# Maxima split as columns before they are turned, and GpSimd scales the attention outputs

## The chip, the cores and the metric

The kernel runs on one core of one Trainium2 chip. The metric is the device time of one execution in microseconds, and the median of several runs is what is compared. The core has five engines that run their own instruction streams and meet only at semaphores: TensorE (PE, matmuls), VectorE (DVE), ScalarE (ACT), GpSimd (POOL) and SyncE (SP, which here issues DMAs). Each engine works through its stream in order; an instruction that waits holds up all behind it on its engine.

## What is computed

The reference normalizes x (4 x 512 tokens of 256 features), and adds to it an attention over each of 4 sequences and a feed-forward part with 8 experts of which each token takes two, beside a shared one.

```
xn = _layernorm(x)
x = x + attention(xn) + ffn(xn)

# attention, with 8 heads of 8 features, and 4 queries for each key head
scores = jnp.einsum('bsqhd,bthd->bqhst', qh, kh) * scale
probs = jax.nn.softmax(scores, axis=-1)
a_dot = jnp.einsum('bqhst,bthd->bsqhd', probs, vh)
a_mem = sigma_q @ memory / (sigma_q @ memory_norm)
out = a_dot * (1.0 - w) + a_mem * w
```

The change touches only `probs` (the maximum that is taken off before the exponential) and the scaling of `a_dot` by its denominator and by `1 - w`.

## The kernel before

The program runs in stages: normalization and projections, the shared feed-forward part for half of the tokens with the routing, the attention, the experts, and the shared part for the other half. The change lies in the attention, from about 146 to 520 us of the profile.

**Steps.** The attention has 32 steps (`STEPS`), one for each of 4 sequences and 8 heads. Two steps, an even and an odd one, are a pair: their outputs share one PSUM bank and are taken out together. The first four and the last four steps are written out, the others run in loops of four (`blk`). In the names, `i` is the step and `s` is `i` modulo 4; every buffer indexed with `s % 2` or `a` alternates from step to step.

**Scores.** A step has 16 score matmuls (L1398, 128 keys by 512 queries, bf16 parts), in four quarters `t` of four; two of them form a tile `v` (0 to 7). A score goes to one of three PSUM banks that are used in turn (`RING`, 18 turns in a step: 16 scores, the transposed maxima at turn `MAX_AT`, the transposed outputs at `OUT_AT`), and ACT takes its exponential (L718, `u` = 0 to 15). Behind each quarter TensorE multiplies the exponentials of the quarter before with the values (`weighted_values`, L1345), eight matmuls in the trace; the last quarter of a step is done in the first quarter of the next.

**Maxima.** The softmax needs the maximum of each query over the keys, and has it two steps ahead: beside the scores of step i, TensorE computes the scores of step i + 2 with queries on the partitions (`max_scores`, L1251, the hidden matmuls) into four other banks, and VectorE reduces them (L980) to `smax`, 128 queries by 16 columns (8 tiles of two halves). The second tile of a step waits until VectorE has done the last maximum of the step before.

**From the maximum to the scores.** In quarter 0 of step i TensorE turns the maxima of step i + 1 (`transpose_max`, L1303, an fp32 transposition to 16 rows by 128). ACT negates them (`negate_max`, L671) between exponentials 3 and 4. GpSimd splits each into three bf16 parts whose sum is the fp32 value (`split_m`, L520 to L526, four operations that each wait for the one before). SP then issues six DMAs (`m_rows`, L407, one for each half and part), which put the parts as three more rows under the stacked queries `q_st`; the keys have ones there, so the score matmul itself takes off the maximum. The first score of step i + 1 waits for those DMAs (`m_loaded`).

**Orders that matter.** GpSimd does, for step i: `stage_v` (L512, which copies the head's values and must wait until TensorE is done with the values of step i - 2), then `split_m`, then in steps 1 to 7 four or five indirect DMAs that scatter rows to the experts (L503), then in odd steps `add_o` (L534, adds a pair's outputs to `acc`). Before the loop it adds eight blocks of memory outputs (L546) between the split of step 0 and that of step 1; VectorE makes them with two operations each (L1021). SP issues the loads of the stacks for step i + 3 between two `m_rows`. ACT issues the loads of the experts' weights, 1.5 MB each, behind the exponentials of steps 0 to 3 and, for the last four, ahead of those of steps 28 to 30.

**Outputs.** In each even step ACT copies the outputs of the pair before from PSUM (L677), TensorE turns them in quarter 2 (`transpose_o`, L1334), ACT copies that (L682), and VectorE, ahead of its last maximum of the step, takes the reciprocals of the denominators (`finish_o`, L1049, 32 columns) and multiplies the 256 output columns by them and by `mixw[:, 3:4]`, which is 1 - w (L1051).

Of the kernel before, what the change touches and what calls it, by code (L numbers as in the profile page):

```python
# [19 lines left out]
BF16 = mybir.dt.bfloat16  # L20
# [17 lines left out]
def build(nc, x, wqT, wkT, wvT, memory, memory_norm, memory_weight, router_w, w1, w2, w_gate, w_up, w_down, out):  # L38
# [38 lines left out]
    with ExitStack() as ctx:  # L77
# [52 lines left out]
        negm = sb("negm", [16, 2, P])  # L130
        negr = sb("negr", [16, 2, P])
        m_parts = sb("m_parts", [16, 2, 3, P], BF16)
# [76 lines left out]
        ident_ready = sem("ident_ready")  # L209
        consts_ready = sem("consts_ready")  # L210
# [56 lines left out]
        rden_ready = sem("rden_ready")  # L267
        o_ready = sem("o_ready")
# [76 lines left out]
        def _(sp):  # L345
# [56 lines left out]
            def m_rows(i, s):  # L402
                sp.wait_ge(m_ready, i + 1)
                for half in range(2):
                    for c in range(3):
                        row = HALF * half + R + c
                        sp.dma_start(q_st[s % 4][row:row + 1, :, :].rearrange("o g s -> o (g s)"),  # L407
                                     m_parts[8 * half:8 * half + 8, s % 2, c, :]).then_inc(m_loaded[s % 2], 16)
# [62 lines left out]
        def _(pool):  # L471
            count = [0]

            def link(ins):
# [7 lines left out]
                               base=0, pattern=[[-1, P]], channel_multiplier=1).then_inc(ident_ready, 1)  # L482
            pool.memset(router[:, :, :], 0.0).then_inc(router_zero, 1)
# [31 lines left out]
            def split_m(i, s, pairs):  # L515

                a = s % 2
                pool.wait_ge(negm_ready, i + 1)
                wait(pool, m_loaded[a], pairs * 96)
                pool.tensor_tensor(m_parts[:, a, 0, :], negm[:, a, :], zeros[0:16, 0:P], ALU.subtract).then_inc(m_hi, 1)  # L520
                pool.wait_ge(m_hi, i + 1)
                pool.tensor_tensor(negr[:, a, :], negm[:, a, :], m_parts[:, a, 0, :], ALU.subtract).then_inc(m_res, 1)
                pool.wait_ge(m_res, i + 1)
                pool.tensor_tensor(m_parts[:, a, 1, :], negr[:, a, :], zeros[0:16, 0:P], ALU.subtract).then_inc(m_mid, 1)
                pool.wait_ge(m_mid, i + 1)
                pool.tensor_tensor(m_parts[:, a, 2, :], negr[:, a, :], m_parts[:, a, 1, :], ALU.subtract)\  # L526
                    .then_inc(m_ready, 1)

            def add_o(pair, a, b, h):

                pool.wait_ge(o_ready, pair + 1)
                place = acc[:, bass.ds(b * ST, ST), :].rearrange("p t (g c) -> p t g c", g=G)[
                    :, :, :, bass.ds(h * DH, 2 * DH)]
                pool.tensor_tensor(place, place,  # L534
                                   otmp[:, a, :, :].rearrange("p (t g two) d -> p t g (two d)", t=ST, g=G),
                                   ALU.add).then_inc(o_added, 1)

            stage_v(0, 0, 0, 0)
            split_m(0, 0, 0)

# [14 lines left out]
            def steps(blk, b, h0, first=False):  # L556
                for s in range(4):
                    i = blk * 4 + s
                    if not (first and s == 0):
                        stage_v(i, b, h0 + s, s)  # L560
                        split_m(i, s, blk * 2 + s // 2)
                    if isinstance(i, int) and 1 <= i < 8:
                        scatter(*SCATTERS[i])
                    if s == 1 and not first:
                        add_o(blk * 2 - 1, 1, b if h0 == 4 else b - 1, (h0 - 2) % H)
                    if s == 3:
                        add_o(blk * 2, 0, b, h0)
# [22 lines left out]
        def _(act):  # L590
# [77 lines left out]
            def negate_max(i, s):  # L668
                act.wait_ge(maxT_in_psum, i + 1)
                wait(act, m_ready, i - 1)  # L670
                act.activation(negm[:, s % 2, :], ps[0:16, RING[MAX_AT % 3], 0:P], ACT.Copy, scale=-1.0)\  # L671
                   .then_inc(negm_ready, 1)
# [28 lines left out]
            def exps(blk, s, first=False, last=False):  # L701
                i = blk * 4 + s
                for u in range(16):
                    t, g = divmod(u, G)
                    if u == 4 and not last:
                        negate_max(i + 1, s + 1)
# [20 lines left out]
            negate_max(0, 0)  # L727
# [91 lines left out]
        def _(dve):  # L819
# [155 lines left out]
            def maxima(i, s, v, bank):  # L975

                dve.wait_ge(a_ready, i * 8 + (v + 1))
                if v == 0:
                    wait(dve, maxT_in_psum, i - 1)
# [64 lines left out]
            def finish_o(pair, a):  # L1044
# [6 lines left out]
                dve.scalar_tensor_tensor(otmp[:, a, :, :], o[:, :, 0:DH], mixw[:, 3:4],  # L1051
                                         rden[:, a, :].unsqueeze(2).to_broadcast([P, 32, DH]), ALU.mult, ALU.mult)\
                   .then_inc(o_ready, 1)
# [106 lines left out]
        def _(pe):  # L1160
            pe.wait_ge(ident_ready, 1)

# [137 lines left out]
            def transpose_max(i, s):  # L1300
                pe.wait_ge(max_done, i * 8 + 8)
                bank_free(i - 1, MAX_AT)
                pe.transpose(ps[0:16, RING[MAX_AT % 3], 0:P], smax[:, s % 2, :], ident[:, :])\  # L1303
# [74 lines left out]
            def step(blk, s, first=False, ahead=True, last=False):  # L1378
                i = blk * 4 + s
                pair = blk * 2 + s // 2  # L1380
                pe.wait_ge(m_loaded[s % 2], blk * 192 + 96 * (s // 2 + 1))
                for t in range(ST):
# [21 lines left out]
                    if t == MAX_AT // G - 1 and not last:  # L1404
                        transpose_max(i + 1, s + 1)
# [5 lines left out]
                    elif not first:  # L1411
                        weighted_values(i - 1, s + 3, ST - 1)

# [109 lines left out]
```

## Time and profile before

| | |
|---|---|
| Median of three runs | 819.31 us (809.73 to 820.09) |
| Profiled execution | 819.6 us, span 817.8 us |
| PE busy | 711.9 us (87%) |
| DVE busy | 586.4 us (72%) |
| ACT busy | 482.2 us (59%) |
| POOL busy | 150.6 us (18%) |
| Mean granted clock of TensorE | 0.985 |
| Attention steps 0 to 6, 146.49 to 241.79 | 95.3 us |
| Attention steps 7 to 27, 241.79 to 475.74 | 233.95 us |

The profile is one execution on the chip. Its span runs from the first to the last instruction, and all times within it count from the span's start. Engines are named as above; PEld is the loading of weights into TensorE, SPq and ACTq are the DMA-issuing parts of SP and ACT.
### The profile page before, as it was taken

Reading aid. Unit: us, or ns where it says so; the run is one execution under the profiler, and the core shown is the slowest. Engines: PE = TensorE matmul, PEld = TensorE weight load, DVE = VectorE, ACT = ScalarE, POOL = GpSimd, SP = SyncE. Lnnn points to the kernel's source line nnn. Section 1 sums busy time; section 2 is a strip of 40 time slices with the busy share of each in tenths; the row PEclk is TensorE's granted clock in tenths of the full one; section 3 lists DMA queues with packets and bytes.
Section 4 is the critical chain, followed back from the end, with each engine's and each line's share of the span. In section 5 each row is a group of like instructions: output and inputs, shape, how many; then the busy total and the mean of one; then the engine's idle time right before and its main releaser. Section 6 shows DMA issues by size and latency. Waiting matters only on the chain.

```text
span 817.8 us, 14331 instructions
## 1 busy us (share of the span) xinstructions
PE 711.9 (87%) x3976; PEld 371.2 (45%) x3977; DVE 586.4 (72%) x800; ACT 482.2 (59%) x886; POOL 150.6 (18%) x265
## 2 busy tenths in 40 slices
PE   4999999667788888888888888889999999998997
PEld 2455445211122221122122211368777778777887
DVE  4375688657688888888988884376677676675764
ACT  2473401456678878778877778655556555555422
POOL 1000001746452122211222212000000000003750
PEclk9999999879799999999999999999999999999999
DMA  9637000435320011111011163041111111113431
GB/s 318 212 103 282 30 0 16 139 126 191 100 82 28 19 30 30 30 30 30 16 29 30 43 219 108 13 137 51 50 39 51 51 38 51 46 38 111 123 104 51
DMA packets 51295, 65.36 MB, mean 80 GB/s; under 512 B 9512, under 2 KB 44224, under 8 KB 51264
## 3 DMA queue, kind: packets, MB, share of 16 engines
q1 hardware_dynamic: 40192, 40.85, 15.7%
q10 hardware_dynamic: 8000, 15.73, 5.9%
q0 software_dynamic: 3072, 8.39, 3.3%
q8 instruction: 16, 0.26, 0.1%
q14 instruction: 15, 0.12, 0.1%
HBM read 40.15 MB, written 24.38 MB: 79 GB/s over the span
## 4 chain that ended last, share of the span: by engine, by line
PE 58%; issue 13%; ACT 10%; DVE 7%; POOL 4%; DMA 3%; SPq 3%; DVEq 2%; ACTq 1%; POOLq 0%
PE ps L1374 10%; PE ps L1345 9%; PE ps L1226 7%; ACT att L718 6%; PE ps L1398 6%; PE ps L1476 5%; PE ps L1444 5%; DVE smax L980 4%; PE ps L1218 3%; PE ps L1491 3%; ACT att_r L698 2%; DMA att<-m_parts 2%; SPq L407 2%; PE ps L1251 2%; PE ps L1186 2%
## 5 line engine op out<-in xcount | busy, mean ns | idle before, releaser
L980 DVE TENSOR_REDUCE smax<-ps 128x2 f32<-128x1024 f32 x256 | 302.4, 1221 | 64.5 <-PE ps L1251 62.3
L718 ACT ACTIVATE att<-ps 128x512 f32<-128x512 f32 x512 | 267.7, 602 | 102.0 <-PE ps L1398 100.8
L1398 PE MATMUL ps<-att 51*128 51x512 bf16 x512 | 163.0, 390 | 63.9 <-ACT att L718 23.4
L1251 PE MATMUL ps<-att 48*128 48x512 bf16 x512 | 160.7, 391 | 1.4 <-DVE smax L980 1.4
L1398 PEld LDWEIGHTS ps<-att 51*128 51x128 bf16 x512 | 40.1, 94 | 254.4 <-DVE smax L980 104.0
L1345 PE MATMUL ps<-att,v_head 128*32 128x512 f32 x1024 | 139.2, 616 | 1.6 <-ACT o_sb L677 0.6
L1037 DVE TENSOR_TENSOR att_r<-big,att_r 128x1024 fp32r<-128x1024 f32 x76 | 89.8, 1222 | 60.4 <-ACT att_r L698 60.4
L1374 PE MATMUL ps<-att_r 128*128 128x512 f32 x456 | 115.8, 403 | 15.3 <-DVE att_r L1041 13.6
L1374 PEld LDWEIGHTS ps<-att_r 128*128 128x128 f32 x456 | 84.1, 188 | 39.5 <-issue 19.6
L698 ACT ACTIVATE att_r<-big 128x1024 fp32r x74 | 74.4, 1053 | 19.6 <-issue 17.6
L584 POOL DMA_INDIRECT xn<-slot_y,slot x32 | 33.8, 1056 | 229.1 <-DMA slot_y<-xn 219.6
L1444 PE MATMUL ps<-big,xn 128*128 x312 | 73.7, 380 | 0.0
L1226 PE MATMUL ps<-xnT,att 128*128 128x512 f32 x128 | 59.4, 601 | 1.5 <-DVE o_sb L963 0.9
L1444 PEld LDWEIGHTS ps<-big,xn 128*128 128x128 f32 x312 | 56.3, 190 | 6.2
L1476 PE MATMUL ps<-split 128*128 128x512 f32 x192 | 46.6, 392 | 2.3 <-ACT split L771 2.1
L781 ACT ACTIVATE xn<-ps 128x256 f32<-128x256 f32 x39 | 15.0, 384 | 53.6 <-PE ps L1444 53.6
L1251 PEld LDWEIGHTS ps<-att 48*128 48x128 bf16 x512 | 39.2, 94 | 12.0 <-issue 12.0
L512 POOL COPY v_head<-v_all 128x32 f32 (+1 forms) x32 | 6.8, 214 | 201.5 <-PE ps L1345 163.7
L1476 PEld LDWEIGHTS ps<-split 128*128 128x128 f32 x192 | 35.0, 188 | 9.9 <-ACT split L771 2.5
L1226 PEld LDWEIGHTS ps<-xnT,att 128*128 128x128 f32 x128 | 23.3, 190 | 25.5 <-issue 22.7
L1345 PEld LDWEIGHTS ps<-att,v_head 128*32 128x32 f32 x1024 | 20.4, 109 | 28.2 <-issue 17.2
L503 POOL DMA_INDIRECT slot_x<-xn,slot x32 | 31.5, 983 | 8.8 <-issue 8.8
(162 smaller groups left out, 711.2 us busy)
## 6 DMA issues: line engine op xcount, KB each, us to landing
big<-w ACTq DMA_DIRECT2D x8, 1024.0 KB, 5.6
q_stacks<-big SPq DMA_DIRECT2D x12, 512.0 KB
att<-q_stacks SPq DMA_DIRECT2D x64, 96.0 KB, 2.1
slot_x<-zeros SPq DMA_DIRECT2D x1, 4992.0 KB, 17.2
e_x<-slot_x SPq DMA_DIRECT2D x39, 128.0 KB, 2.0
slot_y<-xn SPq DMA_DIRECT2D x39, 128.0 KB, 1.7
big<-w ACTq DMA_DIRECT2D x8, 512.0 KB, 8.1
att<-k_stacks SPq DMA_DIRECT2D x64, 48.0 KB, 2.0
```

Source lines behind the costliest of these rows:

```text
L584: pool.indirect_dma_start(out=gath[:, n % 2, 2 * c + k, :], out_offset=None, in_=slot_y, in_offset=bass.IndirectOffsetOnAxis(ap=slot[:, w: ...
L698: act.activation(e_w_hi[a][:, k, :], w1_sb[:, bass.ds(e, 1), k, :].rearrange("p o n -> p (o n)"), ACT.Copy).then_inc(ew_hi_ready, 1)
L718: act.activation(probs[:, t % 2, g, :], ps[:, RING[turn_of(u) % 3], :], ACT.Exp, scale=SCALE)\
L980: dve.reduce_max(smax[:, s % 2, :].rearrange("p (half v) -> p half v", half=2)[:, :, v], ps[:, bank:bank + 2, :], X_AXIS).then_inc(max_don ...
L1037: dve.tensor_tensor(e_w_lo[a][:, k, :], w, e_w_hi[a][:, k, :], ALU.subtract).then_inc(ew_lo_ready, 1)
L1226: last = pe.matmul(ps[:, bank, :], w[:, k, P * f:P * (f + 1)], xnT[:, k, 512 * n:512 * (n + 1)], start=k == 0, stop=k == KD - 1)
L1251: return pe.matmul(ps[:, bank + half, :], q_st[s][rows, g, P * st:P * (st + 1)], k_st[s][rows, :], start=True, stop=True)
L1345: last = pe.matmul(ps[32 * g:32 * (g + 1), 6, :], v_head[:, s % 2, t, :], probs[:, t % 2, g, :], start=s % 2 == 0 and t == 0, stop=s % 2 = ...
L1374: last = pe.matmul(ps[:, 4 * a + n, :], xs[a][:, k, :], ws[a][:, k, F * n:F * (n + 1)], start=count == 0 and k == 0, stop=count == 2 and k ...
L1398: pe.matmul(ps[:, RING[turn % 3], :], k_st[s][rows, P * t:P * (t + 1)], q_st[s][rows, g, :], start=True, stop=True).then_inc(scores_ready, 1)
L1444: last = pe.matmul(ps[:, 6 + a, 0:D], e_hT[:, a, k, :], w, start=k == 0, stop=k == F // P - 1)
L1476: last = pe.matmul(ps[:, 2 * w + m % 2, :], weights[:, part:part + P], xs[:, k, tokens], start=count == 0 and k == 0, stop=count == 2 and ...
```

## The change

The maxima are split before they are turned, not after. GpSimd's `split_max` takes the 128 x 16 maxima apart into three bf16 parts, 128 x 48, still as columns; TensorE turns all 48 columns with one bf16 matmul against a bf16 identity (`eye`, a copy made by GpSimd at the start); ACT negates 48 rows at once, straight to bf16; SP issues two DMAs of 24 rows in the place of six of 8. GpSimd has no part between the transposition and the DMAs any more. `split_max(i)` stands ahead of `stage_v` in GpSimd's stream and waits for the maxima of step i. The transposition stands behind the weighted values of quarter 0 and waits for the split. VectorE may overwrite `smax` when the split has read it, where before it waited for the transposition.

For the outputs, VectorE takes the reciprocals and multiplies these 32 columns by 1 - w; GpSimd does the multiplication of the 256 columns, ahead of the addition that it did before.

```
             def m_rows(i, s):
-                sp.wait_ge(m_ready, i + 1)
+                sp.wait_ge(negm_ready, i + 1)
                 for half in range(2):
-                    for c in range(3):
-                        row = HALF * half + R + c
-                        sp.dma_start(q_st[s % 4][row:row + 1, :, :].rearrange("o g s -> o (g s)"),
-                                     m_parts[8 * half:8 * half + 8, s % 2, c, :]).then_inc(m_loaded[s % 2], 16)
+                    first = HALF * half + R
+                    sp.dma_start(q_st[s % 4][first:first + 3, :, :].rearrange("c g n -> c (g n)"),
+                                 neg_parts[24 * half:24 * half + 24, s % 2, :]).then_inc(m_loaded[s % 2], 16)
...
+            pool.wait_ge(ident_ready, 1)
+            pool.tensor_copy(eye[:, :], ident[:, :]).then_inc(eye_ready, 1)
...
-            def split_m(i, s, pairs):
+            def split_max(i, s):
...
-                pool.wait_ge(negm_ready, i + 1)
-                wait(pool, m_loaded[a], pairs * 96)
-                pool.tensor_tensor(m_parts[:, a, 0, :], negm[:, a, :], zeros[0:16, 0:P], ALU.subtract).then_inc(m_hi, 1)
+                pool.wait_ge(max_done, i * 8 + 8)
+                wait(pool, maxT_in_psum, i - 1)
+                pool.tensor_tensor(hi, whole, nothing, ALU.subtract).then_inc(m_hi, 1)
                 pool.wait_ge(m_hi, i + 1)
-                pool.tensor_tensor(negr[:, a, :], negm[:, a, :], m_parts[:, a, 0, :], ALU.subtract).then_inc(m_res, 1)
+                pool.tensor_tensor(rest, whole, hi, ALU.subtract).then_inc(m_res, 1)
...
             def add_o(pair, a, b, h):
 
+                pool.wait_ge(rden_scaled, pair + 1)
+                pool.tensor_tensor(otmp[:, a, :, :], oT_sb[:, a, :, 0:DH],
+                                   rden[:, a, :].unsqueeze(2).to_broadcast([P, 32, DH]), ALU.mult).then_inc(o_ready, 1)
                 pool.wait_ge(o_ready, pair + 1)
...
+            split_max(0, 0)
             stage_v(0, 0, 0, 0)
-            split_m(0, 0, 0)
...
                     if not (first and s == 0):
+                        split_max(i, s)
                         stage_v(i, b, h0 + s, s)
-                        split_m(i, s, blk * 2 + s // 2)
...
-                wait(act, m_ready, i - 1)
-                act.activation(negm[:, s % 2, :], ps[0:16, RING[MAX_AT % 3], 0:P], ACT.Copy, scale=-1.0)\
+                wait(act, m_loaded[s % 2], pairs * 32)
+                act.activation(neg_parts[:, s % 2, :], ps[0:48, RING[MAX_AT % 3], 0:P], ACT.Copy, scale=-1.0)\
...
-                    wait(dve, maxT_in_psum, i - 1)
+                    wait(dve, m_ready, i - 1)
...
-                dve.scalar_tensor_tensor(otmp[:, a, :, :], o[:, :, 0:DH], mixw[:, 3:4],
-                                         rden[:, a, :].unsqueeze(2).to_broadcast([P, 32, DH]), ALU.mult, ALU.mult)\
-                   .then_inc(o_ready, 1)
+                dve.tensor_scalar_mul(rden[:, a, :], rden[:, a, :], mixw[:, 3:4]).then_inc(rden_scaled, 1)
...
-                pe.wait_ge(max_done, i * 8 + 8)
+                pe.wait_ge(m_ready, i + 1)
                 bank_free(i - 1, MAX_AT)
-                pe.transpose(ps[0:16, RING[MAX_AT % 3], 0:P], smax[:, s % 2, :], ident[:, :])\
+                pe.matmul(ps[0:48, RING[MAX_AT % 3], 0:P], max_parts[:, s % 2, :], eye[:, :], start=True, stop=True)\
...
-                    if t == MAX_AT // G - 1 and not last:
-                        transpose_max(i + 1, s + 1)
...
                     elif not first:
                         weighted_values(i - 1, s + 3, ST - 1)
+                    if t == MAX_AT // G - 1 and not last:
+                        transpose_max(i + 1, s + 1)
```

TensorE's stream around quarter 0 of step 2, before the change (L1398 is the last score of the quarter, L1251 its hidden matmul, L1303 the transposition of the maxima, L1345 the weighted values):

```order
L1398 MATMUL ps<-att 128x512
L1251 MATMUL ps<-att 128x512
L1303 MATMUL ps<-ident,smax 16x128
L1345 MATMUL ps<-att,v_head 32x512 x4
L1398 MATMUL ps<-att 128x512
```

And the same place with the change, where the lines are ten further down (L1408 the score, L1261 the hidden matmul, L1355 the weighted values, L1313 the transposition):

```order
L1408 MATMUL ps<-att 128x512
L1261 MATMUL ps<-att 128x512
L1355 MATMUL ps<-att,v_head 32x512 x4
L1313 MATMUL ps<-eye,max_parts 48x128
L1408 MATMUL ps<-att 128x512
```

The transposition moved from ahead of the weighted values to behind them, and it stands right ahead of the first score of quarter 1 in TensorE's stream.

GpSimd's stream for step 3, before the change: the copy of the values, the four operations of the split, the scatter, the addition of a pair's outputs.

```order
L512 COPY v_head<-v_all 128x4x8
L520 TENSOR_TENSOR m_parts<-negm,zeros 16x128
L522 TENSOR_TENSOR negr<-negm,m_parts 16x128
L524 TENSOR_TENSOR m_parts<-negr,zeros 16x128
L526 TENSOR_TENSOR m_parts<-negr,m_parts 16x128
L503 DMA slot_x<-xn,slot 4992x256 x5
L534 TENSOR_TENSOR acc<-acc,otmp 128x16x16
```

With the change, for the same step: the four operations of the split on columns, then the copy, the scatter, the multiplication and the addition.

```order
L529 TENSOR_TENSOR max_parts<-smax,zeros 128x2x8
L531 TENSOR_TENSOR max_rest<-smax,max_parts 128x16
L533 TENSOR_TENSOR max_parts<-max_rest,zeros 128x2x8
L535 TENSOR_TENSOR max_parts<-max_rest,max_parts 128x2x8
L517 COPY v_head<-v_all 128x4x8
L508 DMA slot_x<-xn,slot 4992x256 x5
L540 TENSOR_TENSOR otmp<-oT_sb,rden 128x256
L545 TENSOR_TENSOR acc<-acc,otmp 128x16x16
```

The split moved ahead of the copy of the values, and one operation was added ahead of the addition, so that the split of the next step stands behind two operations in odd steps.

## Rows read from the trace of the kernel before

**Rows 1.** Windows by stretch: stretch, length, busy of engines (instructions), granted clock, DMA share, GB/s.

```profile
core 0: us, PE busy (x) PEld busy (x) DVE busy (x) ACT busy (x) POOL busy (x), PEclk, DMA share, GB/s
146.49:156.06 9.57, 8.41 (x57) 1.93 (x57) 9.48 (x10) 8.32 (x17) 8.48 (x12) 1.00 0.14 40
156.06:161.46 5.40, 0.01 (x3) 0.01 (x2) 0.58 (x1) 0.04 (x1) 2.56 (x3) 0.73 0.94 305
161.46:177.92 16.46, 10.73 (x66) 2.18 (x67) 9.43 (x8) 8.37 (x17) 6.76 (x10) 0.81 0.51 163
...
241.79:475.74 233.95, 198.10 (x1409) 47.37 (x1405) 205.77 (x190) 185.29 (x378) 48.36 (x116) 1.00 0.10 29
```

**Rows 2.** Timeline of step 0: start, duration, engine, line, operation, count, idle before.

```profile
138.25 0.88 DVE L1021 SCALAR_TENSOR_TENSOR big<-ps,mixw,mden 128x256 f32<-128x256 f32 x2
...
140.73 9.83 POOL L546 TENSOR_TENSOR acc<-acc,big 128x512 f32<-128x512 f32 x8
...
148.13 0.27 PE L1303 MATMUL ps<-ident,smax 128*16 128x128 f32 x1 [0.19 <-ACT att L718]
...
148.55 0.37 PE L1398 MATMUL ps<-att 51*128 51x512 bf16 x1
```

**Rows 3.** Chain of waits before step 2: start, duration, what.

```profile
165.63 0.21 POOL v_head L512
165.84 0.42 POOL m_parts L520
...
167.36 0.43 POOL m_parts L526
...
167.80 0.66 SPq L407
...
171.18 6.69 DMA att<-m_parts
```

**Rows 4.** Waits from 130 to 250 us: us in total, times, longest.

```profile
PE ps L1398 <- DMA att<-m_parts: 16.8, 4, 5.8
```

**Rows 5.** Chain of waits at the seam from step 8 to step 9.

```profile
264.21 1.23 DVE smax L980
...
265.58 0.37 PE ps L1398
265.95 0.22 PE ps L1251 x2
...
266.19 0.21 PE ps L1303
266.40 0.99 PE ps L1345 x8
```

**Rows 6.** Timeline of steps 8 and 9 and the start of step 10.

```profile
254.15 0.39 PE L1251 MATMUL ps<-att 48*128 48x512 bf16 x1
254.63 0.09 PEld L1303 LDWEIGHTS ps<-ident,smax 128*16 128x16 f32 x1 [0.39 <-ACT att L718]
254.63 0.28 PE L1303 MATMUL ps<-ident,smax 128*16 128x128 f32 x1
...
263.81 0.48 DVE L1051 SCALAR_TENSOR_TENSOR otmp<-oT_sb,mixw,rden 128x256 f32<-128x256 f32 x1
...
269.81 4.07 SPq L407 DMA_DIRECT2D att<-m_parts  x6
...
273.66 1.06 PE L1345 MATMUL ps<-att,v_head 128*32 128x512 f32 x8
...
275.26 0.38 PE L1398 MATMUL ps<-att 51*128 51x512 bf16 x1 [0.53 <-DVE smax L980]
```

**Rows 7.** Groups by line and shape: busy us, mean ns, idle before and releaser.

```profile
L522 POOL TENSOR_TENSOR negr<-negm,m_parts 16x128 f32<-16x128 f32 x32 | 13.4, 417 | 2.5
...
L534 POOL TENSOR_TENSOR acc<-acc,otmp 128x256 f32 x12 | 8.6, 719 | 73.4 <-DVE otmp L1051 73.4
L512 POOL COPY v_head<-v_all 128x32 f32 x24 | 5.1, 214 | 132.2 <-PE ps L1345 132.2
...
L934 DVE TENSOR_SCALAR expert<-expert_f 128x39 int32<-128x39 f32 x1 | 0.2, 184 | 0.0
```

**Rows 8.** A DMA of m_parts that meets nothing (chain), and the start of step 29 (timeline).

```profile
496.96 1.70 DMA att<-m_parts
...
488.25 0.39 PE L1398 MATMUL ps<-att 51*128 51x512 bf16 x1 [0.70 <-DMA att<-m_parts]
```

## What the change will do to the time

> **What bounds the kernel now.** I read the granted clock and the busy times by stretch first, then the stretches where the clock was low. [rows 1] cut the attention stage at the first score matmuls of steps 0 (146.49), 1 (161.46), 2 (177.92), 7 (241.79) and 28 (475.74). From step 7 to step 28 the stage is even: 233.95 us for 21 steps, 11.14 us a step or 22.28 a pair. Steps 0 to 6 took 95.30 us, 13.6 a step, although nothing is computed there that the later steps do not compute; the excess is 17.3 us. In step 0 the work itself took 9.57 us (146.49 to 156.06). Then TensorE did nothing for 5.40 us, and the granted clock of that gap and of the step behind it was 0.73 and 0.81: it went to its lower level, 1.2 GHz, because TensorE had stood still.
>
> What it stood still for is in the waits: the scores of a step waited four times in this region for rows of m_parts, 16.8 us together [rows 4]. The chain before step 2 shows how those rows come to be late [rows 3]. GpSimd first copies v_head (165.63), which had to wait for TensorE, then does four operations of the split until 167.79, then SP issues six DMAs one by one from 167.80, the last at 171.18, and that one lands 6.69 us later. So 12.3 us lie between the start of stage_v and the first score.
>
> In the even stretch another chain closes. At the seam from an even to an odd step it runs VectorE's last maximum, score, hidden-maximum matmuls, transposition 0.21, weighted values 0.99, next score [rows 5]: TensorE's transposition stands on it. At the seam from an odd to an even step the weighted values end at 274.72 (273.66 + 1.06), but the next score starts at 275.26 [rows 6]. The profile puts that 0.53 down to a maximum that ended in the same instant. I read it otherwise: SP's six DMAs run to 273.88, the last begins near 273.24, and where such a DMA meets nothing it lands 1.70 us after its issue begins [rows 8], which gives 274.94, with 0.3 us left for the sequencer. The rows of m are just late in every even step, also where the stage looks even.
>
> **The change, part by part.** *Steps 0 to 7.* The split moves ahead of stage_v and needs only the maxima, which are ready a step earlier, so the order at the seam is transposition, negation, two DMAs. In step 0 this costs something first. GpSimd's eight additions start at 140.73 now, behind the split of step 0, and take 9.83 us [rows 2]; with that split long done, they start when VectorE has delivered the first block at 139.13 (138.25 + 0.88) and end at 148.96. Only then comes the split of step 1. Its four operations have 16 elements per partition. Operations of two inputs cost 0.417 at 128 elements, 0.719 at 256 and 1.23 at 512 (9.83 over eight) [rows 2, 7], some 0.0021 us an element, so by the slope 0.417 - 112 x 0.0021 = 0.18; the copy of 32 elements took 0.214 [rows 7]. I take 0.22, with 0.42 as the upper end (were the number of partitions, 128 and not 16, to count as much as the elements). Four, with 0.08 between dependent ones, are 1.1 to 1.2 us: ready at 150.2. TensorE asks for it at 148.13, and the score behind the transposition, at 148.55 now, comes at about 150.4: 1.9 lost. Step 0 then ends at 156.06 + 1.9 = 158.0.
>
> The rows of step 1 leave ACT near 151, SP needs 2 x 0.68 = 1.4 us (a sixth of the 4.07 in [rows 6] each), and 1.1 us after the issue ends they have landed, before 154: step 1 starts at 158.0 and not at 161.46. From then on the transposition stands some 2.8 us into a step (266.88 below, in a step that starts near 241.79 + 2 x 11.14 = 264.07), negation and hops take 0.6, and the two DMAs are issued 3.4 to 4.7 us into it; even with the worst landing seen (6.69 from the start of the last issue, which is at 4.05) they are there after 10.7 us, about the step's length. With six steps of 10.7 (below) step 7 starts at 158.0 + 64.2 = 222.2. I add 1.0 us for one landing that is late or for a low clock behind the new gap in step 0. Against 241.79 that is **18.6 us less** (bounds: 20.5 with steps of 10.5 and no such loss; 9 if half of the late landings stay).
>
> *A pair of the even stretch.* First, the split (2.0 us, 165.84 to 167.79 in [rows 3]) and four issues (2.7) leave the way of the rows of m, against a transposition 0.7 later; so they come some 4 us earlier, and the 0.54 (275.26 - 274.72) of the even step goes; what is late next there is VectorE's last maximum, which only the second tile waits for. Second, the transposition. In the even step the hidden matmul ends at 254.54 and weighted values could start, but the transposition waits for a bank until 254.63 and ends at 254.91 [rows 6]; in the odd step it takes 0.21 [rows 5]. Behind the weighted values it is one bf16 matmul of 128 columns. Two bf16 matmuls of four times the columns add 0.22 to the chain [rows 5], a quarter of which is 0.06; I take that, with 0.28 as the upper end: 0.37 - 0.06 = 0.31 gained in the even and 0.15 in the odd step. Negation keeps its place in ACT and its 128 columns; it fits between two exponentials. Third, VectorE scales 32 elements and not 256: 0.48 becomes 0.18 (184 ns for 39 elements [rows 7]), and the last maximum, now at 264.21 [rows 5], starts 0.30 earlier. Its upper end is the 0.48 of now.
>
> Against this stands GpSimd, which multiplies before it adds, with the next split queued behind. The scaled reciprocal is there at 264.0; GpSimd needs 0.25 to start, 0.72 for the product (I take the row of the same 256 elements [rows 7]; bounds 0.48, as VectorE took [rows 6], and 1.23), 0.08, 0.72 for the sum and 1.2 for the split: 266.95. TensorE then wants it at 265.58 - 0.30 + 0.61 + 0.99 = 266.88, so it waits 0.1 to 0.15. In even steps no sum stands ahead, and the split ends 0.8 us before it is wanted. A pair gains 0.54 + 0.31 + 0.15 + 0.30 - 0.15 = 1.15. Other paths run close behind (maxima follow each other at 1.2 us in the odd step already), so I take 0.9: steps of 10.7, and over the 10.5 pairs from step 7 to 28 **9.5 us less** (0 to 12).
>
> GpSimd made 256 products in one operation at 0.719 against VectorE's 0.48, 1.5 times as long [rows 6, 7]. The Trainium skill (GPSIMD Engine Reference, Performance versus the Vector engine) says that two-input elementwise work is about twice as slow there and belongs on VectorE; that rule speaks against moving the product. By it the product takes 0.97, the odd step waits 0.25 longer, and the sum over 13 pairs would be 3 us higher.
>
> *The end.* Step 28 takes 12.51 us (475.74 to 488.25), 0.70 of it a wait for m_parts at its end [rows 8] after two weight loads were put ahead; I count 11.0, so 1.5 less, and 0.4 for the same wait of step 29: **1.9 less**. Copying eye (at most 0.42, again 128 elements) lies behind the loading of x; the wait of the maxima for the split instead of the transposition is met a step before it is asked. Both count nothing.
>
> **Sum.** 18.6 + 9.5 + 1.9 = 30.0. The profiled execution took 819.6 us (span 817.8), close to the median of 819.31, so 789.6; I say **790**. One of the three runs took 809.73: how late the landings are varies, and with it the loss, but not the time after it is gone.
>
> **The rivals.** (A) Rows of m still land late beside the weight loads, or the gap in step 0 brings the low clock with it and the next seams too: half of the early gain, 799. For it: 6.69 us for a DMA of 2 KB [rows 3]. Against it: the issues move away from the end of a step, where the loads begin. (B) The split costs 0.42 an operation: 2.0 us instead of 1.2, TensorE waits 0.8 more in each odd step and 0.05 in an even one, the pair gains 0.3 at most, and the gap of step 0 grows by 0.8: 819.6 - 16 - 0.3 x 10.5 - 1 = 799 to 801. (C) The same place, slower: were an operation of the split as dear as the 0.719 of [rows 7], it takes 3.2 us, 2.0 too late in odd and 1.3 in even steps; a pair loses 3.3 - 1.15 = 2.1, sixteen pairs 34, and the early gain of some 16 doesn't cover it: 838. It decides from about 0.6 us an operation. Against it: the four durations fall on one line by elements. (D) The change does not do what it says in the even steps, because the 0.53 was the maximum and not the rows of m: 0.54 more a pair, 5.7 in all, 795; inside my range.
>
> **Chances.** Forecast with D, 783 to 797: 0.60. Better: 0.06. A: 0.15. B: 0.13. C or another loss: 0.06. The range of 8 in 10 goes from 780 (all upper gains, and 5 us of early loss more than I see) to 804 (A and B, and half of both at once). Two per cent, about what a measurement of this kernel tells from no change, is 802.9: faster 0.76 (forecast, better, two thirds of A and a third of B), within 0.18, slower 0.06.
>
> **What would show it.** Right: the first scores of step 1 near 158 and step 7 near 222; no wait of a score for rows of m before step 28; clock 1.00 from step 1 on; pairs of 21.4; four split operations near 0.22 and a product near 0.72. Wrong: TensorE waiting for GpSimd's split at the transposition by more than 0.3 a step; DMA waits at the scores of steps 2 to 5; pairs of 22.3 with maxima back to back.

## The result, and the profile after

The changed kernel takes 790.68 us (median of four runs, 788.21 to 791.61) against 817.8 (four runs, 809.73 to 820.09): a ratio of 0.9681, with an interval of 0.9609 to 0.9753. It is faster, by 27.1 us. The profiled execution took 790.88 us with a span of 789.1, where that of before took 819.6 and 817.8.

Cut at the first scores of the same steps, the two spans compare so:

| stretch | before | after | difference | forecast |
|---|---|---|---|---|
| ahead of step 0 | 146.49 | 147.79 | +1.30 | 0 |
| step 0 to step 7 | 95.30 | 76.12 | -19.18 | -18.6 |
| step 7 to step 28 | 233.95 | 222.67 | -11.28 | -9.5 |
| step 28 to step 31 | 34.06 | 33.15 | -0.91 | -1.9 |
| from step 31 on | 308.03 | 309.41 | +1.38 | 0 |
| sum | 817.8 | 789.1 | -28.7 | -30.0 |

The windows of the kernel after, with the columns of [rows 1]. The first row is step 0, the second steps 1 to 6, the third steps 7 to 27, the last step 28 and the three behind it:

```profile
core 0: us, PE busy (x) PEld busy (x) DVE busy (x) ACT busy (x) POOL busy (x), PEclk, DMA share, GB/s
147.79:161.06 13.27, 10.40 (x59) 2.05 (x59) 9.48 (x10) 8.44 (x17) 8.70 (x13) 0.74 0.14 50
161.06:223.91 62.85, 57.02 (x407) 13.56 (x404) 57.42 (x55) 53.71 (x109) 35.46 (x61) 1.00 0.59 187
223.91:446.58 222.67, 200.35 (x1410) 47.75 (x1407) 202.51 (x189) 188.04 (x378) 37.10 (x127) 1.00 0.11 30
446.58:491.00 44.42, 37.52 (x237) 9.43 (x233) 24.27 (x25) 33.84 (x69) 5.93 (x19) 1.00 0.46 153
```

From step 1 to the end of the attention the granted clock is 1.00, and steps 1 to 6 take 10.5 us each, as long as the later ones (222.67 / 21 = 10.6). The excess of the early steps is gone but for step 0, which took 13.27 us at 0.74. Between step 0 and step 28 no score waits for rows of m any more; [rows 4] had 16.8 us in four waits.

Step 0 itself, from the timeline after (start, duration, operation, idle time before):

```profile
143.02 7.39 POOL L557 TENSOR_TENSOR acc<-acc,big 128x512 f32<-128x512 f32 x6
...
150.49 0.22 POOL L529 TENSOR_TENSOR max_parts<-smax,zeros 128x16 bf16<-128x16 f32 x1
...
151.38 0.21 POOL L535 TENSOR_TENSOR max_parts<-max_rest,max_parts 128x16 bf16<-128x16 f32 x1
...
151.65 0.30 PE L1313 MATMUL ps<-eye,max_parts 128*48 128x128 bf16 x1 [2.40 <-POOL max_parts L535]
151.88 0.10 PEld L1408 LDWEIGHTS ps<-att 51*128 51x128 bf16 x1
...
152.28 1.48 SPq L410 DMA_DIRECT2D att<-neg_parts  x2
...
161.06 0.39 PE L1408 MATMUL ps<-att 51*128 51x512 bf16 x1
```

The split of step 1 stands behind the additions (143.02 + 7.39 = 150.41), and TensorE waits 2.40 us for it. The mean clock of 0.74 says how much of the step ran at 1.2 GHz: 13.27 x (1 - 0.74) = 3.45, which is some 6.9 us at half speed; in the trace they begin at 151.15, inside that gap.

The chain of waits at a seam from an even to an odd step, here from step 10 to step 11 (266.37), which answers to [rows 5]:

```profile
266.10 0.05 DVE rden L1062
...
266.28 1.20 DVE smax L991
...
267.62 0.37 PE ps L1408
...
268.23 1.00 PE ps L1355 x8
269.22 0.17 PE ps L1313
269.39 0.37 PE ps L1408
```

It has the members of before in their new order. The transposition takes 0.17 of the chain where it took 0.21.

The groups by line and shape (busy us, mean ns, idle before and its releaser), which answer to [rows 7]:

```profile
L540 POOL TENSOR_TENSOR otmp<-oT_sb,rden 128x256 f32<-128x256 f32 x16 | 10.0, 626 | 120.3 <-DVE rden L1062 120.3
...
L1313 PE MATMUL ps<-eye,max_parts 128*48 128x128 bf16 x32 | 7.6, 238 | 2.4 <-POOL max_parts L535 2.4
L529 POOL TENSOR_TENSOR max_parts<-smax,zeros 128x16 bf16<-128x16 f32 x32 | 7.1, 221 | 216.3 <-DVE smax L991 216.3
...
L1062 DVE TENSOR_SCALAR rden<-rden,mixw 128x32 f32<-128x32 f32 x16 | 3.9, 241 | 0.6
```

An operation of the split takes 0.221 us. TensorE's idle time ahead of the transposition is the 2.4 us of step 0 and nothing else.

### The profile page after: what moved, and what is told of

The parts are those of the page before. It is cut to its first block, busy times and chain, and to the rows that moved or that the text cites. A ratio compares the mean times of both kernels' runs of the same rounds, so it can differ in the third digit from the quotient of the medians.

```text
span 789.1 us, 14228 instructions
## 1 busy us (share of the span) xinstructions
PE 713.8 (90%) x3976; PEld 373.1 (47%) x3977; DVE 582.3 (74%) x800; ACT 486.8 (62%) x886; POOL 132.3 (17%) x282
## 4 chain that ended last, share of the span: by engine, by line
PE 66%; ACT 11%; issue 10%; DVE 7%; DVEq 2%; POOL 1%; ACTq 1%; DMA 1%; SPq 1%; POOLq 0%
PE ps L1355 13%; PE ps L1384 11%; PE ps L1408 9%; ACT att L729 8%; PE ps L1236 7%; PE ps L1486 6%; PE ps L1454 5%; DVE smax L991 4%; PE ps L1228 3%; PE ps L1501 3%; ACT att_r L709 2%; PE ps L1196 2%; PE ps L1261 2%; PE ps L1344 1%; DVEq L1041 1%
## 5 line engine op out<-in xcount | busy, mean ns | idle before, releaser
L1408 PE MATMUL ps<-att 51*128 51x512 bf16 x512 | 166.4, 386 | 32.9 <-ACT att L729 16.3
L1261 PE MATMUL ps<-att 48*128 48x512 bf16 x512 | 164.0, 387 | 1.4 <-DVE smax L991 1.4
L1355 PE MATMUL ps<-att,v_head 128*32 128x512 f32 x1024 | 137.5, 609 | 1.7 <-ACT o_sb L688 0.6
L1408 PEld LDWEIGHTS ps<-att 51*128 51x128 bf16 x512 | 39.7, 93 | 202.2 <-ACT att L729 95.9
L1486 PE MATMUL ps<-split 128*128 128x512 f32 x192 | 48.2, 402 | 2.3 <-ACT split L782 2.1
L1261 PEld LDWEIGHTS ps<-att 48*128 48x128 bf16 x512 | 38.7, 93 | 12.0 <-issue 12.0
L529 POOL TENSOR_TENSOR max_parts<-smax,zeros 128x16 bf16<-128x16 f32 x32 | 7.1, 221 | 216.3 <-DVE smax L991 216.3
L1355 PEld LDWEIGHTS ps<-att,v_head 128*32 128x32 f32 x1024 | 20.3, 108 | 32.7 <-issue 19.9
```

The costliest lines, as they stand in the source:

```text
L1261: return pe.matmul(ps[:, bank + half, :], q_st[s][rows, g, P * st:P * (st + 1)], k_st[s][rows, :], start=True, stop=True)
L1355: last = pe.matmul(ps[32 * g:32 * (g + 1), 6, :], v_head[:, s % 2, t, :], probs[:, t % 2, g, :], start=s % 2 == 0 and t == 0, stop=s % 2 = ...
L1408: pe.matmul(ps[:, RING[turn % 3], :], k_st[s][rows, P * t:P * (t + 1)], q_st[s][rows, g, :], start=True, stop=True).then_inc(scores_ready, 1)
L1486: last = pe.matmul(ps[:, 2 * w + m % 2, :], weights[:, part:part + P], xs[:, k, tokens], start=count == 0 and k == 0, stop=count == 2 and ...
```

## The experiments

The pair below is the mean of an even and an odd step over steps 8 to 27; the length of a step runs from its first score to that of the next, so a wait for rows ahead of an even step counts in the odd one. Before has 22.28 (11.10 + 11.17), after 21.24 (10.90 + 10.34). The experiments were timed in two groups, each on one chip beside the kernel before, which took 808.24 us there (803.44 to 815.5) and 808.9 (803.7 to 815.06), 17 runs each. The first four below are of the first group, the others of the second.

### Fewer DMAs in the old order

The kernel before, with three DMAs of both halves in the place of six:

```
-                for half in range(2):
-                    for c in range(3):
-                        row = HALF * half + R + c
-                        sp.dma_start(q_st[s % 4][row:row + 1, :, :]..., m_parts[8 * half:8 * half + 8, s % 2, c, :])
+                for c in range(3):
+                    sp.dma_start(q_st[s % 4][R + c:R + c + HALF + 1:HALF, :, :]..., m_parts[:, s % 2, c, :])
```

> The kernel before with three DMAs for the rows of m instead of six (one for each part, both halves at once), nothing else. Theory (the even step starts when those rows land, about 0.54 us late): SP is done 2.0 us earlier in each step, the first score of an even step follows the weighted values, a pair takes 21.75 us, and the four late landings of steps 1 to 7 come 2 us earlier each: 802 to 806 us. Rival (the wait of 0.53 at the even step was VectorE's maximum): a pair stays at 22.29, only the early steps gain, 809 to 812 us.

Measured: 793.15 us (792.56 to 795.46), ratio 0.9823 (0.9757 to 0.9889); pair 21.68 (11.11 + 10.58). The windows of its steps 0 to 6 and 7 to 27:

```profile
147.20:221.10 73.90, 65.10 (x459) 15.41 (x459) 67.32 (x63) 61.08 (x125) 50.17 (x73) 1.00 0.51 168
221.10:448.55 227.45, 199.09 (x1409) 46.60 (x1407) 205.29 (x190) 185.14 (x378) 48.32 (x116) 1.00 0.11 30
```

The seam was judged rightly: the odd step lost 0.60 (0.597 before rounding), so the 0.53 of [rows 6] was a wait for rows of m and not the maximum that the profile names. Rival D falls. What was missed is the early stretch, 73.90 us at a clock of 1.00: 21.4 less than before, by nothing but some 2.4 us of issues. Step 0 shows how. Before (timeline, DMA issues of SP and ACT):

```profile
152.78 3.99 SPq L407 DMA_DIRECT2D att<-m_parts  x6
155.17 0.43 ACTq L723 DMA_DIRECT2D big<-w  x1
155.63 0.73 ACTq L724 DMA_DIRECT2D big<-w  x1
```

and with three DMAs, with the first score of step 1:

```profile
153.48 1.60 SPq L405 DMA_DIRECT2D att<-m_parts  x3
...
155.88 0.43 ACTq L721 DMA_DIRECT2D big<-w  x1
...
156.33 0.49 ACTq L722 DMA_DIRECT2D big<-w  x1
156.71 0.39 PE L1396 MATMUL ps<-att 51*128 51x512 bf16 x1
```

Before, the last rows are issued (to 156.77) beside and behind the 1.5 MB of weights that start at 155.17, and the next score waits until 161.46. With three, the last row is issued by 155.08, ahead of the weights, and the score starts without a wait. With the late landings the gaps go, and with the gaps the low clock. The other steps with loads agree. Before, the last rows of steps 2 and 4 are issued at 171.18 and 200.53, beside loads that start at 171.75 and 200.03, and the scores come at 177.92 and 206.75; those of step 3 are issued by 188.28, ahead of a load at 189.53, and the score comes at 190.42. With three DMAs the last row is 0.80 to 3.41 us ahead of the load in all four steps. That the order against the weights decides is read from these issues; moving the loads of the early steps alone was not tried.

### Six DMAs in the new order

The kernel after, with each of its two DMAs taken apart again into three of one row (8 of the 48 partitions each):

```
-                    sp.dma_start(q_st[s % 4][first:first + 3, :, :]..., neg_parts[24 * half:24 * half + 24, s % 2, :])
+                    for c in range(3):
+                        sp.dma_start(q_st[s % 4][first + c:first + c + 1, :, :]...,
+                                     neg_parts[24 * half + 8 * c:24 * half + 8 * c + 8, s % 2, :])
```

> The changed kernel with six DMAs for the rows of m, one for each half and part, as before. Theory (with the split gone from behind the transposition the rows have some 4 us to spare): they still land more than 1 us ahead of the score in the even stretch, a pair stays at 21.2 us, and only a step beside a weight load may start later: 791 to 794 us. Rival (the number of DMAs is what gave the gain of the pair): a pair of 21.7 or more, 797 us or above.

Measured: 790.86 us (788.2 to 791.47), ratio 0.9777 (0.9712 to 0.9843); pair 21.24, steps 0 to 7 in 76.42. As expected: with the split out of the way there is room for four more issues. Either part alone, the shorter way or the fewer issues, is enough against the late rows; they don't add up.

### The maxima alone, and the outputs alone

The first is the kernel after with VectorE's scaling of before and no product on GpSimd; the second the kernel before with that part of the change only.

```
-                pool.tensor_tensor(otmp[:, a, :, :], oT_sb[:, a, :, 0:DH], rden[...], ALU.mult).then_inc(o_ready, 1)
...
-                dve.tensor_scalar_mul(rden[:, a, :], rden[:, a, :], mixw[:, 3:4]).then_inc(rden_scaled, 1)
+                dve.scalar_tensor_tensor(otmp[:, a, :, :], o[:, :, 0:DH], mixw[:, 3:4], rden[...], ALU.mult, ALU.mult)
```

> The changed kernel with the outputs scaled by VectorE again, so that GpSimd only adds. Theory (the maxima carry nearly all of the gain, the product on GpSimd is free because the split is still ready when TensorE asks for it, and VectorE's shorter scaling lets its last maximum of an even step start about 0.22 us earlier): a pair of steps takes 21.4 us instead of 21.19, and the whole 793 to 794 us. Rival (GpSimd's product delays the split behind it, so that giving it back helps): a pair under 21.1, the whole 788 to 789 us.

> The kernel before with only the outputs changed: VectorE weights the reciprocals, GpSimd multiplies and adds. Theory (VectorE's last maximum stands on the chain of the even step): a pair takes 22.05 us instead of 22.29, steps 0 to 6 stay at some 95 us, the whole is 3 to 4 us below the kernel before. Rival (the rows of m set the start of even steps, whatever VectorE does): a pair of 22.29, no difference.

Measured, the maxima alone: 792.14 us (789.73 to 793.08), ratio 0.9803 (0.9754 to 0.9853), pair 21.43 (10.90 + 10.54). The outputs alone: 808.54 (800.99 to 817.04), ratio 0.9989 (0.9952 to 1.0027), pair 22.03 (11.10 + 10.92). So the outputs part is worth 0.19 a pair in the new order and 0.25 in the old one, as expected. That should be 2 to 4 us in all. For the outputs alone 3 to 4 us less was expected and none is seen; its twelve runs scatter over 16 us.

### The transposition ahead of the weighted values again

The kernel after, with the two lines of the call moved back:

```
+                    if t == MAX_AT // G - 1 and not last:
+                        transpose_max(i + 1, s + 1)
...
                         weighted_values(i - 1, s + 3, ST - 1)
-                    if t == MAX_AT // G - 1 and not last:
-                        transpose_max(i + 1, s + 1)
```

> The changed kernel with the transposition ahead of the weighted values again, as before. Theory (the split ends just when TensorE reaches the transposition behind the weighted values of an odd step, so one place earlier it is late): TensorE waits some 0.8 us for GpSimd in each odd step and 0.2 in each even one, a pair takes 22.0 us, the whole 800 to 804 us. Rival (the order does not matter, the way past the split was all): a pair of 21.2, 791 us.

Measured: 820.2 us (815.93 to 827.45), ratio 1.0188 (1.0125 to 1.025), so 1.3 to 2.5% slower than before; pair 23.53 (11.30 + 12.23). That it loses against the kernel after was expected, the size was missed. The timeline around a transposition:

```profile
261.14 0.21 POOL L535 TENSOR_TENSOR max_parts<-max_rest,max_parts 128x16 bf16<-128x16 f32 x1
261.48 0.10 PEld L1313 LDWEIGHTS ps<-eye,max_parts 128*48 128x48 bf16 x1 [0.62 <-ACT att L729]
261.48 0.23 PE L1313 MATMUL ps<-eye,max_parts 128*48 128x128 bf16 x1 [0.33 <-POOL max_parts L535]
```

In steps 8 to 27 it always starts 0.13 us behind the end of the split (261.48 - 261.14 - 0.21): TensorE waits for it in each. In the kernel after that distance is 0.13 in odd steps and 0.72 in even ones. Asked for 0.99 earlier (the eight weighted values), the transposition should cost 0.99 in odd steps and 0.99 - 0.72 + 0.13 = 0.40 in even ones; measured are 0.40 in the even steps and, in the two odd ones that ran at full clock (steps 23 and 25), 11.27 and 11.32 against 10.32 and 10.41, so 0.95 and 0.91. The rest is the clock, as the windows show:

```profile
226.00:250.20 24.20, 19.73 (x143) 4.78 (x145) 21.00 (x20) 19.11 (x39) 4.39 (x17) 1.00 0.10 29
250.20:253.60 3.40, 3.40 (x16) 0.42 (x12) 0.91 (x2) 1.40 (x4) 0.21 (x1) 0.51 0.02 4
253.60:274.10 20.50, 17.15 (x124) 4.18 (x126) 18.43 (x18) 16.48 (x34) 3.27 (x11) 1.00 0.11 29
274.10:277.50 3.40, 3.40 (x20) 0.56 (x16) 1.07 (x2) 1.58 (x4) 0.21 (x1) 0.51 0.02 4
```

From 250.20 on such a stretch at 0.51 stands in each odd step from 9 to 21 and again in step 27; an odd step with one took 12.4 to 12.5 us, 1.1 to 1.3 more than those without. Neither theory had a low clock without a long gap.

### A longer split

The kernel after, with four more operations of the same shape, on a spare tile, ahead of each split:

```
+                for n in range(4):
+                    pool.tensor_tensor(spare[n], whole, nothing, ALU.subtract)
```

> The changed kernel with four more operations of the same shape, written to a spare tile, ahead of each split on GpSimd. Theory (in odd steps the split has 0.1 us to spare, in even steps 0.7): the split ends 0.6 to 0.9 us later, TensorE waits 0.5 to 0.8 us for it in odd steps and hardly in even ones, a pair takes 21.7 to 22.0 us, the whole 797 to 802 us. Rival (the split has room): a pair of 21.2, 791 us.

Measured: 802.18 us (800.6 to 809.3), ratio 0.9941 (0.9909 to 0.9972); pair 22.10 (11.05 + 11.05). The groups of the added operations and of the transposition:

```profile
L532 POOL TENSOR_TENSOR max_spare<-smax,zeros 128x16 f32<-128x16 f32 x128 | 24.1, 220 | 221.4 <-DVE smax L995 221.3
...
L1317 PE MATMUL ps<-eye,max_parts 128*48 128x128 bf16 x32 | 7.5, 235 | 12.6 <-POOL max_parts L539 11.7
```

Independent operations start every 0.18 us, and the four put the first of the split 0.71 later (from 259.24 to 259.95 in one step). The odd step pays all of that, 0.71, and the even one 0.15, near the 0.12 that is left after its 0.72 - 0.13 of slack. The direction is as expected, the size just above the upper end (22.0 a pair, 802): in odd steps the split has no room at all, and the price that rival B named is real. Only its size, 0.42 an operation, didn't occur.

### The split of step 1 ahead of the additions

The kernel after, with `split_max(1, 1)` ahead of the eight additions of the memory outputs and left out of the loop:

```
             split_max(0, 0)
             stage_v(0, 0, 0, 0)
+            split_max(1, 1)
```

> The changed kernel with the split of step 1 right behind that of step 0 on GpSimd, ahead of its eight additions. Theory (TensorE's gap of 2.40 us in step 0 is the wait for this split, and the low clock of 6.8 us behind it comes from the gap): step 0 takes 9.6 to 9.9 us instead of 13.27, the clock stays at 1.00, the whole is 787 us. Rival (the low clock has another cause): only the gap goes, step 0 takes 11.3 us, 788.7 us.

Measured: 788.06 us (787.55 to 788.71), ratio 0.9761 (0.9722 to 0.9799); step 0 took 11.02 us, not 13.27. The gap of 2.40 is gone, which was expected. But the clock fell all the same, as its window shows:

```profile
151.00:154.40 3.40, 3.40 (x16) 0.54 (x17) 2.18 (x2) 1.39 (x3) 2.79 (x3) 0.52 0.23 81
```

No gap of TensorE over 0.3 us stands in the 2 us ahead of it. So the rival that had the low clock of step 0 come from something else than the gap was right for this kernel, and how much of the 6.9 us in the kernel after was due to the gap stays open: the next kernel, with the same step 0, had a long one again.

### The loads of step 28 apart

The kernel of the experiment before, and the second of the two weight loads that ACT issues ahead of step 28 moved into the middle of that step:

```
+                    if isinstance(i, int) and i == STEPS - 4 and u == 8:
+                        load_expert(5)
...
-            LATE = {-4: (4, 5), -3: (6,), -2: (7,), -1: ()}
+            LATE = {-4: (4,), -3: (6,), -2: (7,), -1: ()}
```

> The kernel with the split of step 1 early, and the loads of one expert's weights (the sixth) issued by ACT in the middle of step 28 and not, with the fifth's, ahead of it. Theory (step 28 takes 12.14 us because ACT issues four DMAs ahead of its exponentials, 2.5 us): step 28 takes 11.0 to 11.3 us, the whole 1 us less than with the early split alone, 786 us. Rival (the data of the loads delays the rows of m or the stacks): step 28 stays at 12 us or the next one grows, 787 us.

The chain of waits of the kernel after at the start of step 28 says what it is about:

```profile
445.82 0.38 ACTq L734
...
446.76 0.53 ACTq L734
...
447.32 0.91 ACTq L735
...
448.33 0.60 ACT att L729
...
448.98 0.39 PE ps L1408
```

ACT issues four DMAs of the two loads in a row, its first exponential of the step starts only at 448.33, and TensorE's next score waits 1.29 us for it. Before, the same four issues stood there (474.38 to 476.70), and the next score, at 477.46, waited 0.89 for the exponential:

```profile
474.38 0.39 ACTq L723
...
475.52 0.53 ACTq L723
476.08 0.62 ACTq L724
476.81 1.09 ACT att L718 x2
```

With the loads apart (timeline; the first row is one of the load that stayed, the second and third the one that moved):

```profile
443.63 0.38 ACTq L738 DMA_DIRECT2D big<-w  x1
...
448.45 0.37 ACTq L738 DMA_DIRECT2D big<-w  x1
448.86 0.81 ACTq L739 DMA_DIRECT2D big<-w  x1
...
455.20 0.39 PE L1412 MATMUL ps<-att 51*128 51x512 bf16 x1
```

step 28 takes 10.81 us (from 444.39), against 12.14 after and 11.92 in the experiment before. The whole takes 783.55 us (782.66 to 786.7), ratio 0.9701 (0.9663 to 0.974): the fastest kernel of this study. The step was expected so, the whole somewhat better than expected: 4.5 us under the experiment before, of which the traces show only the 1.1 of step 28. Its profiled execution, at 786.7 the slowest of its six, can't show the rest in its stages, since it had this window in step 0:

```profile
149.60:156.40 6.80, 6.54 (x30) 0.95 (x28) 4.98 (x5) 3.90 (x8) 5.14 (x6) 0.50 0.23 79
```

Its step 0 took 12.09 us, 1.1 more than with the short stretch. The mean clock of the runs tells more: it was 0.995 in all six runs of the experiment before, 0.993 in this profiled one and 0.999 in the other five, so those five had no such window. As an estimate, 0.004 of 785 us is 3.1 us, which is about the rest. Why the clock stayed up in five runs of six isn't shown.

## Why the prediction was right, and where not

**The time** came out 0.7 us from the forecast and its profiled execution 28.7 from that of before, where 30.0 was the sum. So close a hit is in part luck: the stretches up to step 28 gained 2.4 more than forecast (0.6 and 1.8), and the last steps (1.0) and the rest of the span (2.7) gave 3.7 back. The mechanism of the early steps was read rightly from [rows 1, 3, 4], and it is shown: fewer issues in the old order remove the same waits and the same low clock. What no row of before said is that either of two parts of the change is enough for it; the forecast credits the whole change with a gain that one part of it already has.

**Step 0.** The wait for the split was forecast at 1.9 and came: the score behind the transposition started 2.03 later, counted from the step's start (4.09, from 147.79 to 151.88, against 2.06). The low clock behind it was in the sum with an allowance of 1.0 and cost 13.27 - (158.0 - 146.49) = 1.76 in that step alone, the 0.13 of longer wait included. The forecast has the clock fall because TensorE had stood still. In the kernel before, each of the three low stretches of these steps (from 158.5, 175.6 and 202.9) does begin in a gap of 5.2 to 5.8 us; the split of step 1 moved early shows that a gap isn't needed. Steps 1 to 6 took 62.85 where 64.2 were counted, so the errors met: 76.12 against 76.7.

**The pair.** The terms, against what the experiments took apart:

| term | forecast | measured | from |
|---|---|---|---|
| rows of m late in even steps | 0.54 | 0.60 | before to three DMAs |
| transposition, even and odd | 0.31 + 0.15 | 0.21 + 0.04 | three DMAs to maxima alone |
| outputs, with GpSimd's split later | 0.30 - 0.15 | 0.19 | maxima alone to after |
| sum | 1.15 | 1.04 | |

The term that was mis-sized is the transposition. It was put at 0.06 on the chain, from a slope by columns; it is 0.17. With that the forecast's own working gives 0.37 - 0.17 = 0.20 and 0.21 - 0.17 = 0.04, just what the experiments have. The second step of the difference holds the shorter way of the rows too, but no wait for them was left there. Taking 0.9 for the sum of 1.15, with other paths said to run close behind, was too careful: nothing came up behind, and 10.5 pairs gave 11.28.

**The outputs.** VectorE's operation is 0.241 and not 0.18, so 0.24 is saved and not 0.30; the outputs alone gave 0.25. GpSimd's product takes 0.626 and not 0.72. The split, forecast 0.1 to 0.15 too late in odd steps, is just in time: 0.13 us before the transposition, which is the least distance that any run of the new order shows in steps 8 to 27. 0.19 in the place of 0.25 is what that costs: in steps 5 and 7 of the kernel after, where the distance is still 0.23 and 0.24, the step takes 10.29 against 10.54 with the maxima alone, the full 0.25 less. The split's operations took 0.221, as the forecast had them. With the product at 0.626 against the 0.48 of [rows 6], where VectorE multiplied twice in one operation, GpSimd takes 1.3 times as long here. The Trainium skill (GPSIMD Engine Reference, Performance versus the Vector engine) has about twice; no run here shows that much, and the 3 us that the forecast worked out from it didn't come.

**The end.** Step 28 was to take 11.0 and took 12.14. The step that failed is that its whole excess was counted as gone while only the 0.70 for rows of m at its end was named; ACT's four issues at its start have no term. The rows are no longer waited for, but the issues still are, as taking two of them away shows, and for longer: 1.29 against 0.89, now that the first score of the step no longer waits 0.54 for its rows (475.74 before).

**The rest of the span.** The stages ahead of step 0 and behind step 31 had nothing forecast and lost 2.7 together: the second had a low clock from 717.8 to 721.2, and the first, in which the copy of `eye` is new and the maxima of step 0 go the new way, reached step 0 1.30 later. That start varies from kernel to kernel on both sides of the change: it stands at 146.5 to 147.2 in the three profiles of the old order and at 145.9 to 148.5 in the seven of the new.

**The chances.** The size holds for the first comparison. In the two later ones the kernel before took 808 to 809, and a kernel whose steps are those of after (six DMAs, above) was 2.2% under it, 17 us and not 27, with an interval that reaches to 1.6%. What varies is the kernel before: the forecast's remark that the loss varies and the time after it doesn't was right. The chance of faster adds up to 0.80 from its own parts (0.60 + 0.06 + 0.10 + 0.04), where 0.76 stands.

## What to carry to other kernels

When small transfers share the DMA engines with large loads, look at which is issued first before counting their cost: here 2.4 us less of issues in a step brought 21 us in seven steps, and the rows then went ahead of the weights in all four steps with loads. Look also where two parts of a change reach the same end, by undoing each alone; and before a helper's result is asked for earlier, read how long before the asking it is ready, since 0.13 us of slack was none. An engine that issues DMAs between its own work may delay that work: four issues in a row held ACT's exponentials until TensorE had waited 1.29 us, and spreading the loads over the step took that away.

## What the runs showed of the hardware

The clock fell without a long stop of TensorE. With the transposition moved forward, stretches of 3.4 us at 1.2 GHz came back in odd steps from 250.20 on, though no gap in the 10 us ahead of them was over 1 us and the kernel before ran its even steps, with its own waits, at 1.00 throughout [rows 1]. In step 0 it fell in the profiled execution of every kernel of the new order, for 3.4 or 6.8 us, whether TensorE had stood still for 2.3 to 3.1 us just before or for under 0.3. In the old order it fell there with the outputs alone, from 149.87 to 153.28 and with no longer gap than that, and not with three DMAs. It differs from run to run of one kernel too, as the clocks of the last one show. What decides it wasn't settled.

The two kernels with late rows also varied most: the kernel before scattered over 11 to 12 us in each of the two groups (17 runs), the outputs alone over 16 (12 runs), three DMAs in the old order over 2.9 (4 runs), the kernels with the split ahead and nothing else added (after, the maxima alone, six DMAs, and the last two) over 1.2 to 4.0 (4 to 6 runs). Late rows are not the only way to it: with the transposition moved forward, four runs scattered over 11.5.
